# Graph values of unit 3 behind eight products of the next step, and nT2's low part ahead of graph output 2

## What was changed

On TensorE the values of graph unit 3 leave the end of a step and go into the start of the next one, behind the first two passes of m = 0 and 2 (eight products). The first two passes of m = 4, which stood there too, go to that tile's place in the row. `graph_values` takes the batch as an argument and is defined earlier. On VectorE the subtraction for nT2's low part goes ahead of `graph_out(2)` in the middle steps. The first step with an MLP has no graph work before it, and the last step is left as it was.

```diff
@@ VectorE, end of a step
                 if b is not None:
                     graph_out(0)
                     graph_out(1)
-                if b is not None and h is not None:
-                    graph_out(2)
                 if h is None:
                     low_part_for_mlp()
...
                 elif a is not None:
                     low_part_for_mlp()
-                if h is None:
+                if b is not None:
                     graph_out(2)
-                if b is not None:
                     graph_out(3)
@@ TensorE, start of a step
+                def graph_values(u, e):
+                    d = u // NT
+                    pe.wait_ge(p2T_done, U * e + u + 1)
+                    if u == 0:
+                        pe.wait_ge(vb_in, 16 * 2 * QUARTERS * (e + 1))
+                    for c, heads in enumerate(HEADS_OF):
+                        rows = len(heads) * NONGT
+                        first = (d * NC + c) * CH
+                        last = mm(bk[G_BK[u]][:, heads.start * HW:heads.stop * HW], p2T[0:rows, u, c],
+                                  VB[0:rows, first:first + len(heads)].rearrange("p h w -> p (h w)"),
+                                  start=True, stop=True)
+                    last.then_inc(o2_psum, 1)
...
-                        for m in (0, 2, 4):
+                        for m in (0, 2):
                             if k == 0 and not (isinstance(b, int) and b == 0):
                                 pe.wait_ge(o2_done, U * (b - 1) + m // 2 + 1)
                             for n in (0, 1):
                                 mm(hidden(m), w1[PASSES[n][0]][:, k, m * P:(m + 1) * P], nT2[0][:, k, 0:L],
                                    start=(n == 0 and k == 0), stop=False)
+                    if not (isinstance(b, int) and b == 0):
+                        graph_values(3, b - 1)
                 everything = range(3)
-                for m, passes in ((0, (2,)), (1, everything), (2, (2,)), (3, everything), (4, (2,)),
-                                  *((m, everything) for m in range(5, NM))):
+                for m, passes in ((0, (2,)), (1, everything), (2, (2,)), *((m, everything) for m in range(3, NM))):
                     if b is not None:
+                        if m == 4 and not (isinstance(b, int) and b == 0):
+                            pe.wait_ge(o2_done, U * (b - 1) + 3)
                         if m == 6 and not (isinstance(b, int) and b == 0):
                             pe.wait_ge(o2_done, U * b)
@@ TensorE, end of a step, middle steps
-                        graph_values(0)
+                        graph_values(0, b)
                         graph_transpose(3)
-                        graph_values(1)
+                        graph_values(1, b)
...
                     if b is not None:
-                        graph_values(2)
-                        graph_values(3)
+                        graph_values(2, b)
```

More of the change, by code:

```diff
@@ L1652, in graph_transpose @@
                     last.then_inc(p2T_psum, 1)
[L1654 to L1665, removed]
                 scores(10)
```

## The program it belongs to

```python
# block
normed = adaln(x, cond, w_adaln1, b_adaln1)
q, k, v = (normed @ w.T + b for each of wq, wk, wv), 16 heads of 16
x = x + softmax(q k^T / 4) v @ wo.T + bo
normed = adaln(x, cond, w_adaln2, b_adaln2)
x = x + gelu(normed @ w1.T + b1) @ w2.T + b2           # 1024 hidden

# graph attention, its v is the block's x
self_feat = concat(v, q_rows) @ W_self.T + b_self
for d in range(2):                                      # adjacency and its transpose
    cond = A.sum(-1);  vb = A @ w_bias + b_bias
    aff = qh kh^T / 4, masked where cond <= 0, + vb     # 20 keys, 16 heads
    out_t = softmax(aff) kv
    output = output + out_t @ Wout[d] + bout[d]
return v + relu(output)
```

## Baseline

| What | Value |
| --- | --- |
| time, median of 3 (lowest to highest) | 431.25 us (431.23 to 431.43) |
| the profiled execution's own time | 430.88 us |
| span of the profile | 429.1 us |
| TensorE busy | 408.0 us, 95% |
| VectorE busy | 330.9 us, 77% |
| ScalarE busy | 252.1 us, 59% |
| GpSimd busy | 155.9 us, 36% |
| matmuls of TensorE waiting for nT2's low part (L1227) | 2.1 us in 7 waits |

### One profiled run, no edit

One profiled execution on the slowest core, in us unless ns is written; L12 is line 12 of the kernel. 1 busy time (PEld: TensorE's weight loads), 2 busy tenths in 40 slices (PEclk: granted clock), 3 DMA queues, 4 the chain that ended last, 5 costly groups with the idle time before them and its releaser, 6 DMA issues. The chain is left out here.

```text
span 429.1 us, 10407 instructions
## 1 busy us (share of the span) xinstructions
PE 408.0 (95%) x3586; PEld 360.4 (84%) x3586; DVE 330.9 (77%) x788; ACT 252.1 (59%) x505; POOL 155.9 (36%) x169
## 2 busy tenths in 40 slices
PE   7979999999999999999999999999999999998985
PEld 7867799879997899879997889879997889677974
DVE  1587467968988688868988788868987768868865
ACT  6346647574846566664837575655837574556433
POOL 5820335042443245043534245043524234035323
PEclk9979999999999999999999999999999999999999
DMA  7791630016300170017200260017100450101000
GB/s 262 253 304 56 178 76 2 3 31 165 91 5 28 47 185 25 2 28 192 60 2 26 75 155 25 2 28 206 46 2 26 113 117 3 28 6 54 26 6 25
DMA packets 25753, 31.79 MB, mean 74 GB/s; under 512 B 8048, under 2 KB 18048, under 8 KB 25472
## 3 DMA queue, kind: packets, MB, share of 16 engines
q1 hardware_dynamic: 25440, 30.94, 26.0%
q10 hardware_dynamic: 288, 0.52, 0.4%
HBM read 16.16 MB, written 2.11 MB: 43 GB/s over the span
## 5 line engine op out<-in xcount | busy, mean ns | idle before, releaser
L965 DVE TENSOR_REDUCE mx<-bk 128x2 f32<-128x512 f32 x128 | 84.2, 684 | 8.0 <-PE bk L1462 7.5
L1462 PE MATMUL bk<-KS,QS 126*128 126x256 f32 x256 | 54.9, 303 | 2.8 <-DMA KS<-mask_scratch 1.9
L738 ACT ACTIVATE cw_f<-bk 128x512 f32<-128x512 f32 x64 | 36.4, 596 | 28.4 <-PE bk L1491 27.6
L1491 PE MATMUL bk<-QS,KS 128*128 128x256 f32 x256 | 52.0, 299 | 0.2
L515 POOL TENSOR_TENSOR adj_i<-adj_i,edge 128x880 f32<-128x880 f32 x7 | 13.4, 1919 | 91.1 <-DVE cnt L991 91.1
L1462 PEld LDWEIGHTS bk<-KS,QS 126*128 126x128 f32 x256 | 40.1, 197 | 6.8 <-DVE mx L965 2.4
L1491 PEld LDWEIGHTS bk<-QS,KS 128*128 128x128 f32 x256 | 37.3, 188 | 9.6 <-issue 5.9
L738 ACT ACTIVATE PT_late<-bk 128x512 f32<-128x512 f32 x64 | 36.3, 595 | 7.3 <-PE bk L1491 6.4
L535 POOL TENSOR_TENSOR s<-s,mx 128x320 f32<-128x320 f32 x28 | 20.5, 733 | 53.1 <-DVE mx L1117 53.1
L1085 DVE COPY OT<-bk 128x256 f32<-128x256 f32 x32 | 13.5, 421 | 24.0 <-PE bk L1574 24.0
L495 POOL TENSOR_TENSOR hT_lo_part<-hT_lo_part_f,cw 128x512 fp32r<-128x512 f32 x14 | 17.7, 1284 | 27.0 <-DVE hT_lo_part L1021 27.0
(11 more groups left out here) (252 smaller groups left out, 1159.3 us busy)
## 6 DMA issues: line engine op xcount, KB each, us to landing
QS<-qp SPq DMA_DIRECT2D x23, 256.0 KB, 4.6
KS<-kp SPq DMA_DIRECT2D x23, 256.0 KB, 5.7
adj_i<-in_adj SPq DMA_DIRECT2D x8, 440.0 KB, 4.2
xt<-in_x SPq DMA_DIRECT2D x8, 256.0 KB, 2.8
x<-in_x SPq DMA_DIRECT2D x8, 256.0 KB, 2.6
out<-acc SPq DMA_DIRECT2D x7, 256.0 KB, 2.2
ow_lo_f<-in_ow_w SPq DMA_DIRECT2D x1, 1280.0 KB, 10.4
gw<-in_gat_w SPq DMA_DIRECT2D x1, 1024.0 KB, 7.0
```

Source lines behind the costliest of these rows:

```text
L738: nc.scalar.activation(PT[n % PT_HEADS].rearrange("p t q -> p (t q)"), ST_BK[n % 2][:], ACT.Exp, scale=SCALE).then_inc(exp_done, 1)
L965: nc.vector.tensor_reduce(mx[:, t, n:n + 2], S_BK[j % 2][:].rearrange("p (h q) -> p h q", h=2), AX_X, ALU.max).then_inc(max_done, 1)
L1462: last = mm(S_BK[j % 2][:, i * L:(i + 1) * L], QS[0:SCORE_K, n + i, t * P:(t + 1) * P], KS[0:SCORE_K, n + i, :], start=True, stop=True)
L1491: last = mm(ST_BK[n % 2][:, t * L:(t + 1) * L], KS[:, n, t * P:(t + 1) * P], QS[:, n, :], start=True, stop=True)
```

## Timing with the edit

Faster: a run takes 0.87% less time than it did.

The changed kernel took 426.74 us (median, 426.62 to 427.91), the kernel before 431.24 us (430.79 to 431.43) beside it: ratio 0.9913, 95% interval 0.9892 to 0.9933. It is faster by 0.9%, 4.5 us, with 2.9 to 4.7 us inside the interval. The forecast was 431.0 us, practically no change, in 430.0 to 431.9.

The account below looks back on a forecast made before the run. TensorE, busy 95% of the span, was taken to bound the kernel. The low part 0.49 us sooner against 0.48 us of deferred products netted 0.0 to 0.1 us at each of six seams: 431.0 us, range 430.0 to 431.9.

Parts of the forecast that it names:

- the low part would start at the same time and be ready some 0.5 us sooner: VectorE's nT2 low part: start unchanged at 252.3 to 252.4 us, ready about 253.37, first low product 0.49 us sooner.
- 0.73 us a half: VectorE's subtractions for nT2's low part before the change: 252.40 to 253.86 us, taken as 0.73 us for each half.
- the seam nets 0.0 to 0.1 us: TensorE between two steps: low part 0.49 us sooner, less 0.48 us of products, nets 0.0 to 0.1 at each of six seams.
- that TensorE bounds the kernel and only its waits at the seam can move: Whole kernel: TensorE is busy 95% of the span, so only its waits between two steps, 0.30 us idle at one, can move.
- gelu may start 0.5 us earlier, but TensorE does not wait for it now: ScalarE's gelu after the seam: possibly 0.5 us earlier, with no gain counted because TensorE does not wait for it.
- charging the four deferred products (0.48 us): TensorE at the seam: four hi products of m = 4 move behind the low part and cost 4 x 0.12 = 0.48 us.
- the first seam, without graph work: The seam without graph work: the low part is in time either way, so no gain was counted there.
- The rival on the slow side: Six seams: low part stays 0.73 us a half, four products paid in full, 6 x 0.48 = 2.9 us, 434.1 us; slower 0.15.

## Afterwards

### Why the prediction was wrong

The main cause. In each of six steps VectorE's second subtraction for nT2's low part ran beside a GpSimd add and took 0.95 us; the change took that add away from it, and it took 0.41. Everything in the step hangs on this low part through a chain that TensorE does not show as idle: the first two tiles of the hidden layer, ScalarE's gelu, VectorE's casts, low parts and maxima, GpSimd's low parts, and then TensorE's second layer. So 0.52 us are saved in each step, 47.82 to 47.30. The kernel before with only GpSimd's add held back until graph output 3 has the same step of 47.30 us and takes 428.15 us against 431.07.

- Right: the low part would start at the same time and be ready some 0.5 us sooner, because GpSimd's add waits for graph output 2 and moves behind. Estimated 0.49 us; measured 0.52 (3.39 to 2.87 us from the start of unit 2's values). Its figure for before, 0.73 us a half, was the mean of two unlike ones, 0.58 and 0.95.
- Right, as far as it went: four products less in front are paid behind, and the seam nets 0.0 to 0.1 us. The second layer's first product came 0.07 us sooner.
- Wrong, and the step that failed: that TensorE bounds the kernel and only its waits at the seam can move, so "gelu may start 0.5 us earlier, but TensorE does not wait for it now" and its lead was put at nothing. Gelu started 0.52 us earlier (4.69 to 4.17), and TensorE did wait for what comes of it: 0.13 us for the third cast, 0.07 and 0.10 us around the first maximum and the score products, and about 0.12 us for GpSimd's last low part. Together with the 0.07 us at the seam these make the 0.5 us of a step. With the signal that starts gelu given four products later, and nothing else changed, about half of it came back (step 47.54 us). And with the values of unit 3 back at the end of the step, TensorE waited 2.9 us for the low part in the six steps, more than the 1.8 us of the kernel before, and the time was still 426.47 us: the waits at the seam did not set it.
- Wrong: charging the four deferred products (0.48 us) against the 0.49 us that the low part came sooner. They lie on TensorE, which had slack behind the seam, and the chain had none. With VectorE's old order and the products still deferred, TensorE's second layer began 0.46 us later than in the kernel before, and the step was 47.84 us, the same as before within 0.02.
- Wrong: the first seam, without graph work, would give nothing because its low part is in time. There TensorE itself set the first pair, behind twelve products. With eight ahead of it, the pair and gelu came four products sooner, and by the end of the second layer's first half TensorE stood 0.42 us further ahead of the kernel before (from 0.59 at 67 us to 1.01 at 71 us of the trace). With GpSimd's add held back on the kernel before, this first step gained nothing.
- The rival on the slow side, four products paid in full for 2.9 us, did not come true: the second subtraction did not stay slow, and with VectorE's old order, where it did, the four products behind cost the step nothing. Moving the values of unit 3 did neither good nor harm, as the 426.47 us without that move show.

The sum: 6 x 0.52 + 0.42 = 3.5 us, inside the interval of 2.9 to 4.7 us. The other 1.0 us of the 4.5 between the medians is not explained by the change as far as the traces show. The two profiled executions differ by 0.6 us already at 61 us, where both programs are still the same: the first 30 warm-up products took 6.50 us in one and 5.39 in the other. The kernel before also scatters by more than that by itself: 428.86 to 431.84 us in seventeen executions beside the experiments, with mean granted clocks of 0.984 to 0.995. At a mean clock of 0.995, three executions of it took 430.27 to 430.37 us and three of the changed kernel 426.62 to 426.84, a difference of 3.4 to 3.8 us that fits the sum; but two at 0.994 took 428.86 and 429.12, so the clock is not all of the scatter.

The Trainium skill, page "SBUF — State Buffer", section "Who interferes with whom", says that a VectorE operation with two SBUF inputs and a GpSimd operation that reads SBUF contend for a pair of ports that is locked exclusively, so that the later one is blocked until the first is through. The trace agrees in the main: GpSimd's add ran from 252.67 to 253.59 us, and the subtraction that began at 252.91 ended at 253.86, 0.27 us behind it; the first half, begun at 252.40 beside an add that ended at 252.71, ended at 252.98, again 0.27 us behind. That is less than the 0.41 us that a half takes alone, so some 0.14 us of it was not held up. The add, which began beside the first half, was slower too, 0.92 us against 0.74 for the next add of its line. Read so, the loss is the time until the add ends, and not a share of a rate.

### What to carry to other kernels

When an operation takes twice its time in one place (0.95 against 0.41 us), look at what GpSimd does there, and move the work that is in no hurry: one wait on GpSimd gave 0.7% here with every other order kept. A TensorE that is 95% busy can still be paced by a chain through other engines, whose waits are gaps of 0.1 us inside merged rows; compare the lengths of the same rows in two places, or follow the chain from its first signal, before calling an engine's lead worthless. Products that are taken from in front of a signal cost nothing behind it if the engine has slack there; four of them, 0.47 us, cost nothing here.

### What was not expected of the hardware

- VectorE's subtraction of 128x256 with both inputs in SBUF took 0.41 us alone and 0.95 us when it began 0.24 us behind a GpSimd add, and the step's length followed it almost one to one.
- A delay of 0.47 us given to ScalarE at the head of the chain was 0.26 us at VectorE's third cast: the four gelus between closed up from 1.79 to 1.57 us.
- After TensorE had stood for 1.6 us at each seam (granted clock 1.00), the granted clock was 0.55 in the next 3.4 us, the lower level (1.2 GHz) for most of it, and matmuls came 0.21 us apart instead of 0.11. That was with graph output 2 behind the low part and the products that wait for it in front; the step was 51.08 us. A stand of 0.3 us a seam, as in the kernels before and after, had no such effect in those steps.
